# First two convolution units issued inside the attention drain, with product tiles placed in the memory of the attention stacks

**Trace summary.** How to read it: one execution, slowest core, us unless ns; L and a number is a source line. 1 busy time by engine, 2 the same in 40 slices (tenths; PEclk the granted TensorE clock), 3 DMA queues, 4 the chain that set the end, 5 groups by cost and what they waited for, 6 DMA issues and landing times. The chain is left out here.

```text
span 1065.5 us, 20427 instructions
## 1 busy us (share of the span) xinstructions
PE 939.9 (88%) x7237; PEld 655.8 (62%) x7237; DVE 770.8 (72%) x1443; ACT 620.2 (58%) x1739; POOL 460.6 (43%) x806
## 2 busy tenths in 40 slices
PE   0876899999999999986577999999999999999995
PEld 0754667767677777754344566666666666666663
DVE  7986888898989797988555657657575765657554
ACT  0767789999989989987467763323332232332131
POOL 0014323232323232333167645857567575756420
PEclk9998899999999999998788999999999999999998
DMA  9697646665686668672068755534544453454000
GB/s 364 184 176 163 110 66 134 116 134 115 129 161 130 130 119 179 122 170 68 21 184 246 227 133 120 140 92 112 138 129 109 115 143 92 112 135 115 20 12 29
DMA packets 67095, 138.35 MB, mean 130 GB/s; under 512 B 4817, under 2 KB 37649, under 8 KB 61617
## 3 DMA queue, kind: packets, MB, share of 16 engines
q1 hardware_dynamic: 66992, 137.04, 55.1%
HBM read 103.38 MB, written 16.86 MB: 113 GB/s over the span
## 5 line engine op out<-in xcount | busy, mean ns | idle before, releaser
L626 ACT ACTIVATE probs<-ps_s,neg_bias 128x256 f32<-128x256 f32 x512 | 237.2, 482 | 42.2 <-DVE neg_bias L851 41.2
L1249 PE MATMUL ps_c<-w_qkv,prod_hi 128*128 128x512 f16 (+3 forms) x1024 | 218.9, 305 | 14.5 <-DVE gated L1463 7.7
L1398 POOL TENSOR_TENSOR prod_lo<-prod,prod_hi 128x1024 f16<-128x1024 f32 x64 | 140.2, 2195 | 146.2 <-ACT prod_hi L1332 120.8
L844 DVE TENSOR_REDUCE row_max<-ps_s 128x4 f32<-128x1024 f32 x128 | 156.4, 1222 | 60.6 <-PE ps_s L420 59.5
L1292 PE MATMUL ps_h<-y_hi,w_qkv 128*128 128x256 f16 x704 | 158.4, 273 | 0.0
L1292 PE MATMUL ps_h<-y_lo,w_qkv 128*128 128x256 f16 x704 | 158.4, 273 | 0.0
L443 PE MATMUL ps_p<-x_halves,w_qkv 128*128 128x256 f16 x1344 | 156.2, 273 | 1.3 <-DVE qk L857 1.3
L1249 PE MATMUL ps_c<-w_qkv,prod_lo 128*128 128x512 f16 (+3 forms) x512 | 149.5, 305 | 0.0
L1249 PEld LDWEIGHTS ps_c<-w_qkv,prod_hi 128*128 128x128 f16 x1024 | 100.4, 99 | 78.6 <-issue 22.3
L443 PEld LDWEIGHTS ps_p<-x_halves,w_qkv 128*128 128x128 f16 x1344 | 131.6, 98 | 16.5 <-DVE qk L857 1.8
L1500 DVE SCALAR_TENSOR_TENSOR g<-h,ffn_scal,ps_h 128x256 f32<-128x256 f32 x88 | 41.9, 477 | 129.7 <-ACT h L1363 129.7
(11 more groups left out here) (212 smaller groups left out, 1704.5 us busy)
## 6 DMA issues: line engine op xcount, KB each, us to landing
stack<-qk SPq DMA_DIRECT2D x90, 256.0 KB, 6.2
x_halves<-in_ctx_gate SPq DMA_DIRECT2D x16, 1024.0 KB, 9.8
xT<-in_ctx_gate SPq DMA_DIRECT2D x16, 1024.0 KB, 7.1
w_chunk<-in_wffn SPq DMA_DIRECT2D x8, 1056.0 KB, 12.4
toeplitz<-filt_halves_dram SPq DMA_DIRECT2D x8, 1024.0 KB
w_qkv<-toeplitz SPq DMA_DIRECT2D x32, 256.0 KB, 4.5
late_pieces<-in_wpieces SPq DMA_DIRECT2D x7, 768.0 KB, 6.5
y1T<-in_wproj SPq DMA_DIRECT2D x5, 1024.0 KB, 15.4
```

What stands on the lines that cost most here:

```text
L626: ins = act.activation(probs[:, slot % 4, w, s, :], ps_s[:, 2 * (slot % 2) + w, s, :], ACT.Exp, bias=neg_bias[:, slot % 2, w, s:s + 1], sc ...
L844: dve.tensor_reduce(row_max[:, hp], ps_s[:, 2 * hp:2 * hp + 2], AX, ALU.max).then_inc(max_done, 1)
L1249: ins = pe.matmul(ps_c[:, n % 2, mb * P:D], x[:, h % 2, cols].rearrange("p g i j -> p (g i j)"), toep[:, h % TOEP_SLOTS, half, 0:D - mb * ...
L1398: pool.tensor_tensor(prod_lo[:, h % 2, at], prod[:, h % 2, at], prod_hi[:, h % 2, at], ALU.subtract).then_inc(lo_ready, 1)
```

**Starting point.**

| quantity | value |
|---|---|
| median of 3 runs | 1067.1 us (1066.47 to 1067.44) |
| the profiled execution's own time | 1067.26 us |
| its span in the trace | 1065.5 us |
| PE busy | 939.9 us (88%) |
| DVE busy | 770.8 us (72%) |
| ACT busy | 620.2 us (58%) |
| POOL busy | 460.6 us (43%) |
| mean granted TensorE clock | 0.969 of full speed |
| attention's last instruction on ACT | starts at 530.29 us |
| first product of the second block | starts at 532.31 us |

**Task.**

```python
def attention(x):                     # 16 heads of 32
    a1, a2 = softmax(q1 @ k1.T / s), softmax(q2 @ k2.T / s)
    return ((a1 - lam * a2) @ v) @ o_w.T

def convolution(y1, k, bias, c):      # c: ctx_2048, 32 filters of 512 taps, 8x8 channel pairs each
    kv = y1[:, :, :, None, :] * c[:, :, None, :, :]
    y = irfft(rfft(kv, n=1024) * rfft(k, n=1024))[..., :512] + kv * bias
    return einsum('bhijl,bhil->bhjl', y, c)

def feed_forward(y2):
    return (silu(y2 @ tern(w1).T) * (y2 @ tern(w3).T)) @ tern(w2).T

y1 = layernorm(x + attention(x))
y2 = layernorm(y1 + convolution(y1, k, bias, c))
out = layernorm(y2 + feed_forward(y2))
```

**Patch.** The product tiles and `ps_s` become shared between the two blocks: the products lie in the room of `stack` (which the last scores have read), and `ps_c`, `ps_r`, `ps_f` are the four banks of `ps_s`. In the drain DVE, ACT and POOL form three quarters of filter 0's products (groups 0 to 23 of 32, which need batches 0 to 5 alone) and the first half of filter 1's. PE runs units 0 and 1 after the last projection. The second block starts with the last quarter of filter 0, the gates of units 0 and 1, and unit 2.

```diff
+LAST_PAIR = slice(24, 32)
+EARLY = ((0, slice(0, 8)), (0, slice(8, 16)), (0, slice(16, 24)), (1, slice(0, 16)))
+def product_part(dve, t, h, at): ...   # one tensor_tensor: prod <- y1T * ctx_cols, of the groups in `at`
+def product_hi(act, t, h, at): ...     # act.copy: prod_hi <- prod
+def product_lo(pool, t, h, at): ...    # pool.tensor_tensor: prod_lo <- prod - prod_hi
+def conv_unit(pe, t, n): ...           # the 12 matmuls of conv(n), unchanged, into ps_s[:, n % 2]
# attention, PE drain
                         project(s, c)
+                pe.wait_ge(t["toep_loaded"][0], 16)
+                pe.wait_ge(mixedT_ready, last + 15)
+                pe.wait_ge(t["early_lo"], 1)
+                conv_unit(pe, t, 0).then_inc(t["conv_done"], 1)
+                pe.wait_ge(resid_done, m * SB + 1)
+                pe.wait_ge(t["early_lo"], 2)
+                conv_unit(pe, t, 1).then_inc(t["conv_done"], 1)
                 for k in range(2):
                     for s in range(SB):
                         pe.wait_ge(y1_ready, m * SB + s + 1)
# attention, ACT drain
                 copy_mixed(13, ps_p[:])
+                for k in range(2):
+                    act.wait_ge(t["early_prod"], k + 1)
+                    product_hi(act, t, *EARLY[k]).then_inc(t["early_hi"], 1)
                 o_high(2)
...
                 o_high(3)
+                for k in range(2, 4):
+                    act.wait_ge(t["early_prod"], k + 1)
+                    product_hi(act, t, *EARLY[k]).then_inc(t["early_hi"], 1)
# attention, POOL drain
                     .then_inc(inv_spread_ready, 1)
+                for k in range(4):
+                    pool.wait_ge(t["early_hi"], k + 1)
+                    product_lo(pool, t, *EARLY[k]).then_inc(t["early_lo"], 1)
# attention, DVE drain
+                early_product(0)
+                early_product(1)
                 mix(14)
...
                 output(2)
+                early_product(2)
+                early_product(3)
                 output(3)
# second block, PE
-                if n < UNITS:
+                if 2 <= n < UNITS:
                     conv(n)
# second block, ACT (POOL alike, with product_lo and lo_ready)
-                if u % PAIRS_B < 2 and n // PAIRS_B + 1 < FILTERS:
+                if n > 0 and u % PAIRS_B < 2 and n // PAIRS_B + 1 < FILTERS:
                     split(n // PAIRS_B + 1, u % PAIRS_B)
-            split(0, 0)
-            split(0, 1)
+            act.wait_ge(prod_ready, 3)
+            product_hi(act, t, 0, LAST_PAIR).then_inc(hi_ready, 3)
# second block, DVE
-                if 0 <= n - 1 < UNITS:
+                if 2 <= n - 1 < UNITS:
                     gate(n - 1)
-                if u % PAIRS_B < 2 and n // PAIRS_B + 1 < FILTERS:
+                if n > 0 and u % PAIRS_B < 2 and n // PAIRS_B + 1 < FILTERS:
                     product(n // PAIRS_B + 1, u % PAIRS_B)
-            product(0, 0)
-            product(0, 1)
+            product_part(dve, t, 0, LAST_PAIR).then_inc(prod_ready, 3)
+            gate(0)
+            gate(1)
# build
+        keep(ctx, "stack_room", [P, B * KC * S])
+        t["prod"], t["prod_hi"], t["prod_lo"] = ...   # views of stack_room
+        t["ps_s"] = ctx.enter_context(nc.psum_tensor("ps_s", [P, 4, D], F32))
```

More of the change, by code:

```diff
@@ L183, in gate_source, with conv_unit, product_part, product_hi @@
     return bass.AP(tensor=d["ctx_gate"].tensor, offset=h * 2 * CH * B // 2 * D, ap=[[B // 2 * D, 2 * CH], [0, CH], [1, B // 2 * D]])
+LAST_PAIR = slice(24, 32)
+EARLY = ((0, slice(0, 8)), (0, slice(8, 16)), (0, slice(16, 24)), (1, slice(0, 16)))
+def conv_unit(pe, t, n):
+    h, bp = n // (B // 2), n % (B // 2)
+    for mb in range(KC):
+        cols = slice(2 * (bp * KC + mb), 2 * (bp * KC + mb) + 2)
+        for k, (x, half) in enumerate(((t["prod_hi"], 0), (t["prod_hi"], 1), (t["prod_lo"], 0))):
+            ins = pe.matmul(t["ps_s"][:, n % 2, mb * P:D], x[:, h % 2, cols].rearrange("p g i j -> p (g i j)"),
+                            t["toep"][:, h % TOEP_SLOTS, half, 0:D - mb * P],
+                            start=(mb == 0 and k == 0), stop=(mb == KC - 1 and k == 2), skip_group_check=True)
+    return ins
+def product_part(dve, t, h, at):
+    n = at.stop - at.start
+    rows = t["y1T"][:].rearrange("p q (c r s) -> p (q c r) s", c=KC // 2, r=2)[:, at, h * CH:(h + 1) * CH]
+    cols = t["ctx_cols"][h % 2].rearrange("p (g j) -> p g j", j=CH)[:, at]
+    return dve.tensor_tensor(t["prod"][:, h % 2, at], rows.unsqueeze(3).broadcast_to([P, n, CH, CH]),
+                             cols.unsqueeze(2).broadcast_to([P, n, CH, CH]), ALU.mult)
+def product_hi(act, t, h, at):
+    return act.copy(t["prod_hi"][:, h % 2, at], t["prod"][:, h % 2, at])
+def product_lo(pool, t, h, at):
+    return pool.tensor_tensor(t["prod_lo"][:, h % 2, at], t["prod"][:, h % 2, at], t["prod_hi"][:, h % 2, at], ALU.subtract)
 def attention(nc, t, d):
@@ L196, in attention @@
         x_hi, x_lo, xT, qk, w_chunk = (t[k] for k in ("x_hi", "x_lo", "xT", "qk", "w_chunk"))
-        x_stage = sb("stack", [P, B * KC * S], F32)
+        x_stage = t["stack_room"]
         stack = x_stage[0:3 * HD, :].bitcast(F16).rearrange("p (b j a w s) -> p b j a w s", b=NBLK, j=PER_BLK, a=2, w=2)
@@ L242, in attention @@
         ident_zero, ident_ready = sem("ident_zero"), sem("ident_ready")
-        ps_s = ctx.enter_context(nc.psum_tensor("ps_s", [P, 4, SB, S], F32))
+        ps_s = t["ps_s"][:].rearrange("p k (a n) -> p k a n", a=SB)
         ps_t = ctx.enter_context(nc.psum_tensor("ps_t", [P, SB, S], F32))
@@ L945, in output, with early_product @@
                     dve.tensor_tensor(o_lo[:, o_at(m, blk), :], o_whole[:], o_hi[:, o_at(m, blk), :], ALU.subtract).then_inc(o_lo_ready, 1)
+                def early_product(k):
+                    dve.wait_ge(t["cols_loaded"][EARLY[k][0]], 16)
+                    product_part(dve, t, *EARLY[k]).then_inc(t["early_prod"], 1)
+                early_product(0)
+                early_product(1)
                 mix(14)
@@ L1097, in convolution_feed_forward @@
             t[k] for k in ("toep_loaded", "cols_loaded", "gate_rows_loaded", "piece_loaded"))
-        prod = sb("prod", [P, 2, GROUPS, CH, CH], F32)
-        prod_hi = sb("prod_hi", [P, 2, GROUPS, CH, CH], F16)
-        prod_lo = sb("prod_lo", [P, 2, GROUPS, CH, CH], F16)
+        prod, prod_hi, prod_lo, conv_done = (t[k] for k in ("prod", "prod_hi", "prod_lo", "conv_done"))
         gated = sb("gated", [P, GATED, D], F32)
@@ L1123, in convolution_feed_forward @@
         pieces = lambda c: late_pieces[:, c % PIECE_SLOTS - 1, :] if c % PIECE_SLOTS else first_pieces
-        ps_c = ctx.enter_context(nc.psum_tensor("ps_c", [P, 2, D], F32))
-        ps_r = ctx.enter_context(nc.psum_tensor("ps_r", [P, D], F32))
-        ps_f = ctx.enter_context(nc.psum_tensor("ps_f", [P, D], F32))
+        ps_c, ps_r, ps_f = t["ps_s"][:, 0:2], t["ps_s"][:, 2], t["ps_s"][:, 3]
         ps_h = ctx.enter_context(nc.psum_tensor("ps_h", [P, 2, 2, S], F32))
@@ L1133, in convolution_feed_forward @@
         rounded_done, ternary_done = sem("rounded_done"), sem("ternary_done")
-        prod_ready, hi_ready, lo_ready, conv_done, gated_done, sums_done = (
-            sem("prod_ready"), sem("hi_ready"), sem("lo_ready"), sem("conv_done"), sem("gated_done"), sem("sums_done"))
+        prod_ready, hi_ready, lo_ready, gated_done, sums_done = (
+            sem("prod_ready"), sem("hi_ready"), sem("lo_ready"), sem("gated_done"), sem("sums_done"))
         mix_ready, gate_in_ready, u_done, u_copied, z_ready, y1s_ready = (
@@ L1242, in conv @@
                     pe.wait_ge(toep_loaded[h % TOEP_SLOTS], 16 * (h // TOEP_SLOTS + 1))
-                if bp % 2 == 0:
+                if n == 3:
+                    pe.wait_ge(lo_ready, 3)
+                elif h >= 1 and bp % 2 == 0:
                     pe.wait_ge(lo_ready, 2 * h + bp // 2 + 1)
                 wait(pe, gated_done, n - 1)
[L1246 to L1252, removed]
+                conv_unit(pe, t, n).then_inc(conv_done, 1)
             def sum_gated(h):
@@ L1270, in skip_product @@
                 wait(pe, y2_lo_ready, r - 1)
-                pe.matmul(ps_f[:], skip_mix[:], gate_in[:], start=True, stop=True, skip_group_check=True).then_inc(u_done, 1)
+                pe.matmul(ps_f, skip_mix[:], gate_in[:], start=True, stop=True, skip_group_check=True).then_inc(u_done, 1)
             def y2_transposes(r):
@@ L1330, in split @@
                 wait(act, conv_done, (h - 1) * PAIRS_B)
-                at = slice(half * half_groups, (half + 1) * half_groups)
-                act.copy(prod_hi[:, h % 2, at], prod[:, h % 2, at]).then_inc(hi_ready, 1)
+                product_hi(act, t, h, slice(half * half_groups, (half + 1) * half_groups)).then_inc(hi_ready, 1)
             def round_of(p):
@@ L1349, in u_copy @@
                 wait(act, y1s_ready, r)
-                act.copy(spread[:], ps_f[:]).then_inc(u_copied, 1)
```

(26 more changed lines are left out.)

**Effect.** Change in run time: -0.45%.

The changed kernel takes 1062.6 us (median of 6 runs, 1059.9 to 1065.4) against 1067.1 us before. The ratio is 0.9955, with a 95% interval of 0.9941 to 0.9969, so 3.3 to 6.3 us were gained, 4.5 us between the medians. Its runs spread over 5.5 us, those of the kernel before over 1.7 us. The profiled execution took 1061.45 us, with a span of 1059.6 us. Its gain of 5.9 us in span is above that of the medians, so differences of single traces are read here as positions, and the gain is read from the timed runs.

A forecast was written before the change was run, and what follows sets the result against it. It took the second block's start as latency-bound, PE full from about 600 us; SyncE's loads leave 5.2 us earlier and the lead carries through: 1067.1 - 5.2 = 1061.9, say 1062.0 us, range 1058.8 to 1065.0.

The forecast's parts named there:

- the 5.2 us forecast: Start of the second block: filter 2's gate rows go out near 544.6 instead of 549.79 us, a lead of 5.2 us.
- From 600 us on PE is full, so the end moves with the start of that stretch: From about 600 us: PE is full at full clock, so the 5.2 us lead reaches the end almost whole.
- The first unit's gate holds the second product of filter 1, and roundings and loads hang on that: Second block's start: that product comes at about 536, 5 us earlier; piece load near 541.8 instead of 547.0.
- The lead is that of filter 2's gate rows, whose transfer keeps its length: SyncE's queue: gate rows go out near 544.6 us; their 13.94 us transfer stays, as the same loads queue ahead.
- Units 0 and 1 go into PE's idle time ahead of the `y1` transposes: Drain: both units are put into PE's idle 5.73 us ahead of these transposes.
- 0.5 us for POOL and DVE slowing each other in the drain: Drain: later early products fit between outputs; with this 0.5 us allowance the second block begins at 532.8 instead of 532.3.
- The case for a slower kernel: Drain work delays residual and norm by 3 us or more, DMA fixes gate rows' landing: near 1070 us; slower 0.04.

**Why the prediction held, and which of its steps didn't.**

The prediction was 1062.0 us, range 1058.8 to 1065.0; the median is 1062.6. The direction, the size and the place of the gain held; two of its steps missed, by 1.5 us each, and cancelled. That the lead came out at the 5.2 us forecast is in that part luck.

**The main cause.** The gain comes from SyncE's group of loads that begins with weight piece 3 (the piece, token rows, the Toeplitz tile, the columns of filter 3 and the gate rows of filter 2). Before, it went out 14.7 us after the second block began, and the transfer engines had stood still for 4.8 us (a share of 0.04 from 543.2 to 548.0 us). The issue of piece 3 waits for ACT's roundings, and those stand behind the split of the second product of filter 1, which DVE formed behind the first unit's gate. Before, that gate had to wait for the split of its products and for the 12 matmuls of its unit; with the change both are done in the drain, the product starts at 535.77 us instead of 540.97, and the group goes out after 10.8 us. Holding that group back by one added wait, with all else of the change in place, took the whole gain away (1067.8 us against 1067.7 before, ratio 0.9999, 0.9989 to 1.0009), though TensorE's granted clock over the block's first 60 us stayed at 0.88 (0.89 with the change, 0.83 before). Reordering one product in the old kernel, with no work moved at all, sent the group out 2.1 us earlier and gained 1.3 us (ratio 0.9988, 0.9978 to 0.9997).

**From 600 us on PE is full, so the end moves with the start of that stretch.** Held. From 720 to 800 us PE is busy for 80.00 us in both kernels, and the lead in the profiles is 5.53 us from the gate of unit 32 to that of unit 120, without a step in between.

**The first unit's gate holds the second product of filter 1, and roundings and loads hang on that.** The chain held, one of its sizes didn't. That product starts at 535.77 instead of 540.97 us (about 536 predicted). ACT's rounding then waited 2.48 us for its weight piece, which landed at 541.9 us (about 541 predicted), and the piece load went out at 543.3 where 541.8 had been forecast: the landing and the steps between it and SyncE were taken 1.5 us too short. The lead of the piece load was 3.7 us, not 5.2.

**The lead is that of filter 2's gate rows, whose transfer keeps its length.** This step failed. The transfer took 12.47 us instead of 13.94, which made up for 1.5 us of the issue that came late; with a lead of 3.75 us at the issue, the gate behind it came 5.2 us earlier all the same (558.59 against 563.81). And the issue of that load isn't what counts: held back 4 us alone, it took 7.16 us instead of 12.47, and the kernel stayed at 1062.6 us (ratio 0.9953, 0.9935 to 0.9970). In all three kernels it landed about 5 us behind the columns of filter 3, the load issued just ahead of it (4.9 us before, 4.6 with the change, 5.1 held back, by the starts of the DVE instructions that waited for each), so its landing went with what stood ahead of it in the queue, and not with its own issue. Sent out 5.4 us early, it pushed the others back, and the time rose to 1067.7 us. What the group must bring in time are also filter 3's columns, 128 KB: they release a product, through it ACT's split and roundings, and through those SyncE's next group; and in DVE's program the gate that needs the gate rows stands behind that product. Swapped with the gate rows, 1 MB, they released that product 4.6 us later after the block's start, and the kernel took 1069.6 us, more than before (ratio 1.0016, 1.0005 to 1.0027). Sent out 8.5 us earlier, they brought nothing over the change (1064.5 us, ratio 0.9967, 0.9952 to 0.9983), as the gate rows then bound, landing 13.2 us after their issue. The prediction read the one wait that the chain names (13.94 us for gate rows) and left out the small load in front of it in the same queue.

The Trainium skill ("DMA: Bandwidth & Descriptors", section "Two DMAs through the same engine are not ordered") says that within one queue of one DMA engine descriptors start in order. The swap agrees: behind the gate rows the columns took 13.26 us to land, ahead of them they were there 8.4 us after their issue.

**Units 0 and 1 go into PE's idle time ahead of the `y1` transposes.** They did fit, 3.42 us for both behind the projection, and PE's idle time there fell from 5.73 to 2.46 us. But that isn't the gain. With both units put back into the second block and only the products early, 3.0 of the microseconds stayed by the ratio (1063.5 us against 1067.6, ratio 0.9972, 0.9961 to 0.9982). What the moved units add is 0.9 us by the medians and 1.8 by the two ratios, and no run parts it from zero.

**0.5 us for POOL and DVE slowing each other in the drain.** It was 0.64 us in the profile (from the mix of the last but one head to the second block's start, 19.92 against 19.28). The two later early products took 2.78 us on DVE, of which the first overlaps POOL's 2.67 us of subtractions; the same sizes take 0.64 and 1.23 us elsewhere in this trace. The Trainium skill ("SBUF — State Buffer", section "Who interferes with whom") says that a DVE instruction with two SBUF inputs contends with a GpSimd instruction that reads SBUF; the 0.9 us over the sum agree. But whether that is what the 0.64 us are isn't shown: the kernel with the group of loads held back has the same early work in its drain, a mix took 1.87 us there instead of 0.97 beside the subtractions, and the stretch was 19.27 us long. That the 0.5 us allowed for it came close may be luck.

**The case for a slower kernel.** The prediction's strongest rival asked for 3 us of delay in the drain and for transfers that fix the landing whatever the issue. The first didn't come. The second was half right: what stands ahead in the queue set when the gate rows landed, and with half the bytes in eight weight pieces the changed kernel took 1060.4 us, 2.2 us less by the medians and 3.8 by the ratios. But 4 to 9 us had been expected of that, and the chain then went through POOL's work, so bytes alone don't bind either.

**What stays open.** Gate rows sent early cost 9.7 us from the block's start to the last tile in the profiles (524.8 against 515.1), but that execution was its kernel's slowest; by the medians it is 5.1 us. Most of the loss arises at filter 4's gate rows: issued 38.0 us after the block's start (37.8 with the change), they took 16.18 us to land instead of 9.0, and their first gate ran at 54.3 us instead of 46.9. That a group going out 3.3 us late stretches the load behind it by that much is argued and not shown. The wider spread of the changed kernel's runs is open too.

**What to carry to other kernels.**

Where a stage starts with loads that one queue issues in program order, look for stretches in which nothing is in flight, and ask which computed value SyncE is waiting for: work that is far from the bottleneck (here a product and three roundings) can hold the queue, and moving it earlier can be worth about as much as the empty time that it closes (here the group went out 4.0 us earlier and the kernel gained 4.5). The wait that the chain of waits names is the last one to end, not always the one to move; here a small load behind a large one in the same queue carried the next round of issues. Hold back or swap single loads to find out, since both are one-line changes.

**What the runs showed of the hardware that wasn't expected.**

A load's time is not its own: the same 1 MB of gate rows took 13.94, 12.47 or 7.16 us from issue to landing, and landed 4.6 to 5.1 us behind the load ahead of it each time; the latest issue landed soonest after the block's start. The timed runs also spread more than the kernel before's first six (1066.1 to 1067.8 us): 1059.9 to 1065.4 us in 6 runs of the change, and 1064.1 to 1072.1 us in 10 runs with the gate rows first. The kernel before itself spread from 1065.8 to 1069.1 us in 25 later runs and from 1066.4 to 1071.1 in 17 on another chip, so the spread is not the change's alone.
